# Window attention with its products on four 64x64 tiles, the exponential behind the transposes, and the maximum subtracted on GpSimd

**Profile.** One profiled execution on the slowest core, in us unless ns is written; L12 is line 12 of the kernel. 1 busy time (PEld: TensorE's weight loads), 2 busy tenths in 40 slices (PEclk: granted clock), 3 DMA queues, 4 the chain that ended last, 5 costly groups with the idle time before them and its releaser, 6 DMA issues.

```text
span 234.8 us, 6311 instructions
## 1 busy us (share of the span) xinstructions
PE 217.2 (93%) x2296; PEld 163.0 (69%) x2296; DVE 194.1 (83%) x447; ACT 169.1 (72%) x317; POOL 36.1 (15%) x99
## 2 busy tenths in 40 slices
PE   2586999999999999999999999999997999999993
PEld 1365567777767766777676776666776888888882
DVE  0697687989888789779779879899999999999961
ACT  2434787776896786696596675997797787878782
POOL 8999000101000000000000000000111222221200
PEclk9997999999999999999999999999999999999998
DMA  6779600000000000000000000000002332323244
GB/s 145 144 151 217 114 4 3 0 0 3 0 3 0 3 0 0 0 0 0 0 0 0 0 4 0 3 0 4 1 14 59 65 80 56 79 55 86 48 92 89
DMA packets 35441, 8.94 MB, mean 38 GB/s; under 512 B 35344, under 2 KB 35408, under 8 KB 35424
## 3 DMA queue, kind: packets, MB, share of 16 engines
q1 hardware_dynamic: 34624, 8.61, 17.2%
q0 software_dynamic: 800, 0.11, 0.6%
HBM read 4.52 MB, written 4.19 MB: 37 GB/s over the span
## 4 chain that ended last, share of the span: by engine, by line
PE 77%; DVE 11%; ACT 4%; SPq 3%; issue 2%; DMA 1%; DVEq 0%; ACTq 0%
PE bank L382 13%; PE bank L408 8%; PE bank L368 7%; PE bank L390 6%; PE bank L531 6%; PE bank L397 6%; PE bank L423 6%; PE bank L362 6%; PE bank L510 5%; PE bank L499 4%; PE bank L417 3%; PE bank L519 3%; DVE score_bias L788 3%; PE bank L491 2%; DVE x1n L889 2%; SPq L250 2%
## 5 line engine op out<-in xcount | busy, mean ns | idle before, releaser
L317 POOL COPY x_raw<-image 128x32 f32 (+3 forms) x48 | 14.0, 331 | 186.1 <-PE bank L519 155.7
L620 ACT ACTIVATE k_bd<-bank,bias_k_bd,head_mask 128x512 f32<-128x512 f32 x32 | 23.1, 773 | 25.7 <-PE bank L368 25.7
L382 PEld LDWEIGHTS bank<-k_bd,q_t 64*64 64x64 f32 x512 | 27.2, 133 | 12.9 <-issue 11.8
L382 PE MATMUL bank<-k_bd,q_t 64*64 64x128 f32 x512 | 34.9, 276 | 0.0
L976 DVE TENSOR_TENSOR h_bd<-bank,bias_h 64x512 f32<-64x512 f32 x32 | 22.0, 687 | 3.9 <-PE bank L499 2.8
L854 DVE TENSOR_TENSOR probs<-bank,score_bias 128x512 f32<-128x512 f32 x32 | 22.0, 688 | 3.8 <-PE bank L382 2.8
L889 DVE TENSOR_SCALAR x1n<-image,rstd,shift 128x16 f32<-128x16 f32 (+3 forms) x96 | 24.6, 330 | 0.4
L863 DVE TENSOR_TENSOR probs<-probs,row_max 128x512 f32<-128x512 f32 x32 | 22.1, 692 | 1.1
L861 DVE TENSOR_REDUCE row_max<-probs 128x8 f32<-128x512 f32 x32 | 21.8, 681 | 0.6
L408 PE MATMUL bank<-v_bd,probs_t 128*64 128x66 f32 x512 | 22.0, 228 | 0.3 <-ACT probs_t L638 0.2
L408 PEld LDWEIGHTS bank<-v_bd,probs_t 128*64 128x64 f32 x512 | 17.7, 137 | 5.7 <-issue 4.7
(11 more groups left out here) (97 smaller groups left out, 397.7 us busy)
## 6 DMA issues: line engine op xcount, KB each, us to landing
x_in<-in_x_dram SPq DMA_DIRECT2D x28, 128.0 KB, 3.0
out_dram<-y_out SPq DMA_DIRECT2D x28, 128.0 KB, 2.0
x_in<-in_x_dram SPq DMA_DIRECT2D x8, 64.0 KB, 2.2
out_dram<-y_out SPq DMA_DIRECT2D x8, 64.0 KB, 1.6
rel_run<-in_L_conv_rel_pos_dram SPq DMA_DIRECT2D x4, 28.2 KB
bias_qkv<-in_L_conv_b_qkv_dram POOLq DMA_DIRECT2D x6, 0.2 KB, 2.4
w_qkv_bd<-in_L_conv_W_qkv_dram SPq DMA_DIRECT2D x2, 48.0 KB, 2.3
bias_fg<-in_L_conv_bf_dram POOLq DMA_DIRECT2D x4, 0.0 KB, 2.6
```

What stands on the lines that cost most here:

```text
L382: last = pe.matmul(by_window[b * Q:(b + 1) * Q, n // 2, n % 2], q_t[u][rows, w * Q:(w + 1) * Q], k_bd[u][rows, w].rearrange("c h k -> c (h ...
L620: act.activation(k_bd[u][:, :, h], bank[K_BANK][:, :].rearrange("p (w k) -> p w k", k=Q), ACT.Identity, bias=bias_k_bd[:, h:h + 1], scale= ...
```

**Timings so far.**

- time, median of three: 236.97 us (236.71 to 236.99)
- span of the profiled execution: 234.8 us
- PE (TensorE) busy: 217.2 us, 93%
- DVE (VectorE) busy: 194.1 us, 83%
- ACT (ScalarE) busy: 169.1 us, 72%
- POOL (GpSimd) busy: 36.1 us, 15%
- chain of waits, share on PE: 77%

**Task.**

```python
def window_attention(x):                     # WS = 8, SHIFT = 4, 2 heads of 32
    x = jnp.roll(x, (-SHIFT, -SHIFT), axis=(1, 2))
    xw = windows_of_8x8(x)                   # b, 64 windows, 64 tokens, 64 channels
    q, k, v = split(xw @ W_qkv + b_qkv)
    sim = einsum('bwphc,bwqhc->hbwpq', q, k) * scale + rel_pos[:, ri, rj]
    sim = where(shift_mask, -inf, sim)
    out = einsum('hbwpq,bwqhc->bwphc', softmax(sim), v) @ W_out + b_out
    return jnp.roll(back_to_image(out), (SHIFT, SHIFT), axis=(1, 2))

def row_attention(x):
    f, g, h = x @ Wf + bf, x @ Wg + bg, x @ Wh + bh
    attn = sigmoid(einsum('bhik,bhjk->bhij', f, g))
    return einsum('bhij,bhjo->bhio', attn, h)

x = x + window_attention(group_norm(x))      # 32 groups
x = x + row_attention(group_norm(x))
```

**Modification.**

- Queries, keys and the projection run as 64x64 tiles of 256 columns on all four quarters of the array, in place of one 512-column product with block-diagonal weights. The scores use all four quarters too, in place of the two diagonal ones. Both halves of a chunk's scores are now one group, and the PSUM banks are laid out anew.
- The shifted scores are transposed first. The exponential then reads the transposed scores from PSUM and writes the probabilities, so the separate pass before the transposes is gone.
- GpSimd subtracts the maximum, and it normalizes the chunks from the third on (three parts each). It no longer copies the residual.
- The image is stored by row and column. A chunk is moved in by one pass; the normalization into windows, and the residual added back, have three parts each. The normalized input of the row stage is one pass in place of six, and its residual is transposed from the image directly.
- The loops are unrolled, weighing and projection lie one step later in the pipeline, and the values have three buffers.

The diff, cut to its core:

```diff
...
+        qk_bank = ps("qk_bank", [P, 2, 512])
+        o1_bank = ps("o1_bank", [P, 512])[:, :]
+        s_bank = ps("s_bank", [P, 2, 512])
+        pt_bank = ps("pt_bank", [P, 2, 512])
+        o0_bank = ps("o0_bank", [P, 512])[:, :]
+        v_bank, ot_bank, proj_bank = s_bank[:, 0], o1_bank, pt_bank
+        o_bank = (o0_bank, o1_bank)
+        xt_bank = (pt_bank[:, 0], pt_bank[:, 1], o0_bank, o1_bank)
...
+            def normalize(i):
+                u, pair = i % 2, i // ROWS
+                pool.wait_ge(gn_step, GN_STEPS * (pair + 1))
+                pool.wait_ge(v_done, i - 1)
+                for src, dst in windows(chunk(image, i), xn[u][:, :]):
+                    pool.tensor_scalar(dst, src, rstd[0][:, pair:pair + 1], shift[0][:, pair:pair + 1],
+                                       ALU.mult, ALU.add).then_inc(xn_ready, 1)
+            def shift_scores(i, half):
+                pool.wait_ge(max_ready, 2 * i + half + 1)
+                p = scores_s[i % 2][:, half]
+                pool.tensor_tensor(p, p, row_max[i % 2][:, half].unsqueeze(2).to_broadcast([P, NW, Q]),
+                                   ALU.subtract).then_inc(s_shifted, 1)
+            normalize(2)
+            for half in range(2):
+                shift_scores(0, half)
+            for i in range(CHUNKS - 1):
+                if i + 3 < CHUNKS:
+                    normalize(i + 3)
+                for half in range(2):
+                    shift_scores(i + 1, half)
...
+            def queries_keys(i):
+                if i < FIRST:
+                    pe.wait_ge(xn_first, XN_PARTS * (i + 1))
+                else:
+                    pe.wait_ge(xn_ready, XN_PARTS * (i + 1 - FIRST))
+                if i:
                     pe.wait_ge(q_moved, i)
...
+                    pe.wait_ge(k_moved, HEADS * i)
+                for t in range(2):
+                    for n in range(2):
+                        for b in range(2):
+                            half, rows = (n + b) % 2, slice(b * C, (b + 1) * C)
+                            last = pe.matmul(qk_bank[half * HALF:(half + 1) * HALF, b, t * HT:(t + 1) * HT],
+                                             w_qkv_bd[rows, t, rows], xn[i % 2][rows, half * HT:(half + 1) * HT],
+                                             start=True, stop=True)
+                last.then_inc(qk_done, 1)
+            def scores(i):
                 pe.wait_ge(q_moved, i + 1)
                 pe.wait_ge(k_moved, HEADS * (i + 1))
-                if not first:
-                    pe.wait_ge(s_moved, 2 * (i - 1) + half + 1)
+                if i:
+                    pe.wait_ge(s_moved, 2 * i)
+                    pe.wait_ge(v_moved, 2 * (i + 1))
                 pe.nop(nofuse=True)
-                by_window = bank[S_BANK[half]][:, :].rearrange("p (t2 h w2 k) -> p t2 w2 h k", t2=2, h=HEADS, w2=2)
+                by_window = s_bank[:, :, :].rearrange("p half (t2 h w2 k) -> p half t2 w2 h k", t2=2, h=HEADS, w2=2)
                 for n in range(WP):
...
+                    for m in range(2):
+                        for half in range(2):
+                            b, rows = (m + half) % 2, slice(half * HALF, (half + 1) * HALF)
+                            last = pe.matmul(by_window[b * Q:(b + 1) * Q, half, n // 2, n % 2],
+                                             q_t[i % 2][rows, b, n], k_bd[i % 2][rows, b, n], start=True, stop=True)
                 last.then_inc(s_done, 1)
-            def values(i, u):
-                pe.wait_ge(k_moved, HEADS * (i + 1))
...
+            def transpose_scores(i, half):
+                pe.wait_ge(s_shifted, 2 * i + half + 1)
+                if i >= 2:
+                    pe.wait_ge(x1_done, X1_PARTS * (i - 1))
+                else:
+                    pe.wait_ge(xt_moved, CHUNKS - LOADS)
+                for n in range(2 * HEADS):
+                    last = pe.transpose(pt_bank[:, half, n * P:(n + 1) * P],
+                                        scores_s[i % 2][:, half, 2 * n:2 * n + 2].rearrange("p w2 k -> p (w2 k)"), ident[:, :])
+                last.then_inc(pt_done, 1)
+            def weigh_values(i, half):
+                pe.wait_ge(v_moved, 2 * i + 2)
                 pe.wait_ge(exp_done, 2 * i + half + 1)
...
+                if i:
+                    pe.wait_ge(o_ready, 2 * i - 1)
+                by_window = o_bank[half][:, 0:NW * DS].rearrange("p (w2 b h d) -> p w2 b h d", w2=2, b=2, d=DS)
                 for h in range(HEADS):
                     for b in range(2):
-                        at = (b * HEADS + h) * 2 * DS
                         for t2 in range(2):
...
+                            last = pe.matmul(by_window[t2 * Q:(t2 + 1) * Q, :, b, h],
+                                             probs_t[i % 2][:, half, t2 * HEADS + h, b * Q:(b + 1) * Q],
+                                             v_bd[i % V_BUFS][:, 2 * half + t2, b, h], start=True, stop=True)
                 last.then_inc(pv_done, 1)
-            def transpose_o(i, u):
...
+            def project(i):
                 pe.wait_ge(ot_moved, i + 1)
...
+                for m in range(2):
+                    for half in range(2):
+                        b, rows = (m + half) % 2, slice(half * HALF, (half + 1) * HALF)
+                        last = pe.matmul(proj_bank[b * C:(b + 1) * C, half, 0:HT], w_o[rows, rows], o_t[i % 2][rows, b],
+                                         start=True, stop=True)
+                last.then_inc(proj_done, 1)
...
+            for i in range(CHUNKS - 2):
+                queries_keys(i + 2)
+                if i < LOADS:
+                    if i:
+                        pe.wait_ge(o_ready, 2 * i - 1)
+                    else:
+                        pe.wait_ge(v_moved, 2)
+                    transpose_x(CHUNKS - LOADS + i)
+                transpose_scores(i, 0)
+                scores(i + 1)
...
+                transpose_scores(i, 1)
+                if i:
+                    transpose_o(i - 1)
+                values(i + 2)
...
+                weigh_values(i, 0)
+                if i:
+                    pe.wait_ge(exp_done, 2 * i + 2)
+                    project(i - 1)
+                weigh_values(i, 1)
...
+                act.activation(chunk(image, loaded(i)), x_bank(i), ACT.Identity).then_inc(xt_moved, 1)
...
+            def exponentials(i, half):
                 act.wait_ge(pt_done, 2 * i + half + 1)
-                act.activation(probs_t[u][:, half].rearrange("p t q -> p (t q)"), bank[PT_BANK[half]][:, :],
-                               ACT.Identity).then_inc(pt_moved, 1)
...
+            for i in range(CHUNKS - 2):
+                move_qk(i + 2)
+                if i < LOADS:
+                    move_x(CHUNKS - LOADS + i)
+                exponentials(i, 0)
+                exponentials(i, 1)
+                if i:
+                    move_o(i - 1)
...
+                move_values(i + 2)
...
+            def normalize(i):
+                for src, dst in windows(chunk(image, i), xn[i][:, :]):
+                    dve.tensor_scalar(dst, src, rstd[0][:, 0:1], shift[0][:, 0:1], ALU.mult, ALU.add).then_inc(xn_first, 1)
+            def add_bias(i, half):
+                if half == 0:
+                    dve.wait_ge(s_done, i + 1)
+                other = 0 if i % ROWS == 0 else 1
+                bias = score_bias[:, other, half].rearrange("p t2 h w2 k -> p (t2 h w2 k)")
+                dve.tensor_tensor(scores_s[i % 2][:, half].rearrange("p w k -> p (w k)"), s_bank[:, half], bias,
                                   ALU.add).then_inc(s_moved, 1)
-            def shift_scores(i, u, half):
+            def find_max(i, half):
                 dve.wait_ge(s_moved, 2 * i + half + 1)
...
+                dve.tensor_reduce(row_max[i % 2][:, half], scores_s[i % 2][:, half], AX_X, ALU.max).then_inc(max_ready, 1)
...
+            def add_residual(i):
                 dve.wait_ge(proj_done, i + 1)
...
+                x1 = chunk(image, i).rearrange("p (i x) -> p i x", x=W)
+                proj = proj_bank[:, :, 0:HT].rearrange("p a (i x) -> p a i x", x=HW)
+                for into, of in ((x1[:, :, SHIFT:HW + SHIFT], proj[:, 0]),
+                                 (x1[:, :, HW + SHIFT:W], proj[:, 1, :, 0:HW - SHIFT]),
+                                 (x1[:, :, 0:SHIFT], proj[:, 1, :, HW - SHIFT:HW])):
+                    dve.scalar_tensor_tensor(out=into, in0=of, scalar=bias_o[:, :], in1=into,
+                                             op0=ALU.add, op1=ALU.add).then_inc(x1_done, 1)
             def x1_statistics(i):
...
+                dve.wait_ge(x1_done, X1_PARTS * (i + 1))
+                dve.bn_stats(stats[1][:, i], chunk(image, i)).then_inc(x1_stats, 1)
+            def normalize_x1(i):
+                pair = i // ROWS
+                dve.tensor_scalar(x1n[i % 2][:, :].rearrange("p (s r x) -> p s r x", s=2, x=W),
```

(150 more changed lines are left out.)

544 lines of the change are left out of this document (171 added, 373 removed).

**Outcome.** Faster: a run takes 11.3% less time than it did.

The kernel after takes 210.01 us (median of four runs, 209.74 to 210.14), beside 236.84 us for the kernel before on the same chip. The ratio is 0.8868, with a 95% interval of 0.8856 to 0.8881: 11.3% less time, 26.8 us. The profiled execution has a span of 208.0 us, beside 234.8.

The account below looks back on a forecast made before the run. TensorE was taken to bound the kernel; some 14 window steps at 1.8 us save 25 us, the transition's 2 us gain offsets 2 us of fill and drain, so 237 - 25 = 212 us, range 205 to 226.

Parts of the forecast that it names:

- strongest way to lose: Window step: quarters sharing rows don't overlap, TensorE keeps 8.4 us, GpSimd's subtraction comes late; about 242 us, chance of slower 0.09.
- 0.9 us off the scores: Window step, TensorE: scores on four quarters side by side take 0.61 us per half instead of 1.09.
- 1.4 us off queries, keys and projection: Window step, TensorE: four quarters of 256 columns take half of a 512-column product's 1.02 us, saving 1.4 us.
- the work of a step that it expected: Window step, TensorE: the floor falls from 8.40 to about 6.1 us.
- half a microsecond for waits and hand-offs: Window step: hand-offs, and projection and weighing waiting on ScalarE, lift the floor of 6.1 us to 6.6 us.
- The relief of VectorE: Window step: VectorE loses 1.9 us of subtractions and normalization, regains some 0.3 us for the residual, from 7.00 to about 5.4.
- 14 steps at 1.8 us: Window steps summed: some 14 steps, each 1.8 us shorter, give 25 us.
- 2 us for the row stage's normalized input: Transition to the row stage: one pass in place of six for x1n gives about 2 us.
- 2 us for filling and draining a longer pipeline: Fill and drain: the longer pipeline takes about 2 us back.
- 1.2 to 2 us were assumed: Window step, GpSimd: 1.2 to 2 us per two-input subtraction, 3.4 to 5 us of work with the normalization, hidden by the pipeline.

**Why the prediction was right.**

The prediction was 212 us with a range of 205 to 226; the kernel after takes 210.01 us, and before it took 236.84. The main cause: TensorE sets the window step of the attention before and after, and putting the queries, keys, scores and projection on all four 64x64 quarters of the array cut its work per step from 8.40 to 6.44 us. With only queries, keys and scores taken back to the old shapes the kernel took 233.0 us with a step of 8.02 us, though VectorE and ScalarE kept all their relief. The other half of the cause is that this relief keeps TensorE free of waits: with only the subtraction given back to VectorE the step was 7.30 us.

The quarters do overlap. The prediction's strongest way to lose was that quarters sharing rows would not run side by side. The same 32 records of the scores, 64x64 weights and 128 columns each, take 1.90 us on the two diagonal quarters and 1.04 us on four. The Trainium skill ("TensorEngine Tiling (Array Packing)", Key Properties) says that different tiles can execute their weight loads and products in parallel; the trace agrees, at 1.83 times here.

The terms of TensorE. The prediction took 0.9 us off the scores, by the pace of the value product (0.61 us for sixteen records); they went from 2.05 to 1.04, so 1.0, of which 0.15 is the merging of two groups into one, since the merged group takes 1.90 on two quarters. It took 1.4 us off queries, keys and projection, by halving; these went from 1.05 + 0.86 + 0.86 = 2.77 us to 1.03 + 0.59 = 1.62, so 1.15. That term was too large. At the old pace of 0.86 us for 512 columns, half is an estimate of 0.86 us for queries and keys and 0.43 for the projection; each of the two groups took some 0.16 us more, and why is not shown. The prediction left every other group as it was; the values' products and the transposes of the scores grew by 0.25 us together, and another transpose lost 0.05. So the work of a step that it expected, 6.1 us, came out at 6.44.

The step above that work. The prediction added half a microsecond for waits and hand-offs, 6.6 us in all. The trace shows none: TensorE is busy for 6.44 of 6.44 us. The two errors, work too low by 0.3 us and waits too high by 0.5, partly cancel, by luck.

The relief of VectorE. The prediction sized the work rightly (some 5.4 us per step, measured 5.19) but put no time on it. It buys time only together with the quarters. In the kernel before, giving the subtraction to GpSimd alone made it slower, 241.65 us (ratio 1.0187): VectorE's work fell to 5.7 us per step, TensorE's products stayed as they were, and GpSimd's longer pass (1.04 to 1.28 us for 0.69) came late for the transposes. In the kernel after, giving it back to VectorE costs 16.5 us (226.5 us), with a step of 7.30 us: the residual then comes too late for the bank that the next transposes write. With all of GpSimd's tasks back on VectorE the quarters leave 5 of the 26.8 us (231.5 us). So the gains don't add: the quarters of queries, keys and scores are worth 23 us on top of the relief (17.8 of them between the first and the last projection), the subtraction on GpSimd 16.5 us on top of the quarters, and either nearly alone gives 5 us or less.

The exponential behind the transposes takes 1.3 us of ScalarE's work out of every step, and not one steady step got shorter by it: with the old order the step is 6.45 us. With the old order the kernel took 213.8 us, 4 us more. Two of these lie in the two steps where ScalarE also loads the square root's table and then the exponential's again, 1.28 us each; the rest is not shown.

The sum. The prediction had 14 steps at 1.8 us, 25 us. From first to last projection there are 15 intervals, and they gave 28.7 us, 1.9 each. It had 2 us for the row stage's normalized input, one pass in place of six, in the transition: the stretch from the last projection to the second value product went from 5.64 to 5.50 us, so nothing there, and 1.2 us came in the row steps and the end behind it. That step of the prediction missed. It gave back 2 us for filling and draining a longer pipeline; the first projection alone came 3.3 us later. These misses cancel to 2 us, which is luck too: the mechanism was right, and the closeness of 212 to 210 is not evidence for each term.

What stays open: how the 3.3 us of the start divide. The clock is hardly among them. From 20 to 34 us the granted clock was 0.78 in the kernel after and 0.88 in the one before; with the exponential in its old place it was 0.88 again, and the first projection still came at 46.5 us, beside 46.3. What is left is the deeper pipeline, with one more stage of work ahead of the first projection; no run took it apart, and none tests the deeper pipeline, the unrolled loops or the third buffer of the values alone.

**What to carry to other kernels.**

Where one engine is full in every step, read which of its instructions leave part of it unused, and change those first: block-diagonal products and diagonal quarters kept half of TensorE's array at work on zeros or idle. Then move other engines' work until none of them closes a loop longer than the new step, and look for that loop (here residual, bank, transposes, scores), not for the busiest engine: 6.46 us of VectorE's work made a step of 7.30. Moving work from an engine that isn't the limit to a slower one can cost time, as it did here in the kernel before (236.5 to 241.7 us).

**What the runs showed of the hardware.**

GpSimd was faster at this than the prediction allowed: in the kernel after, a subtraction of 128x512 float32 with a broadcast second input takes 1.04 us, beside VectorE's 0.69, where 1.2 to 2 us were assumed. What GpSimd takes depends on what VectorE does beside it. The groups of GpSimd in steady steps of the kernel after, and of the kernel with the subtraction on VectorE:

```profile
L337 POOL TENSOR_TENSOR scores_s<-scores_s,row_max 128x512 f32<-128x512 f32 x11 | 11.3, 1043 | 18.0 <-DVE row_max L827 18.0
L331 POOL TENSOR_SCALAR xn<-image,rstd,shift 128x448 f32<-128x448 f32 x5 | 3.6, 717 | 0.0
```

```profile
L331 POOL TENSOR_SCALAR xn<-image,rstd,shift 128x448 f32<-128x448 f32 x6 | 6.7, 1116 | 25.9 <-PE s_bank L412 25.9
```

The same normalization takes 0.72 us beside VectorE passes that read at most one tile from SBUF, and 1.12 us where VectorE's subtraction, with both inputs in SBUF, runs beside it. The Trainium skill ("SBUF — State Buffer", Who interferes with whom) states that a VectorE instruction with two SBUF inputs contends with GpSimd's reads, and that one with at most one doesn't, outside VectorE's 2-port modes; both rows agree. In the kernel before with GpSimd subtracting, nearly every second subtraction took 1.28 us in place of 1.04. From 60 to 150 us, VectorE's normalization of 128x512, a pass with one SBUF input, ran beside the start of every subtraction that took 1.28 us and beside none of the others, so a pass with one SBUF input can hold GpSimd up too. The move therefore gave GpSimd the subtraction and at the same time took away the VectorE pass beside which GpSimd was slowest.

A wait that comes back in every step can cost more than its length, through TensorE's clock. With the normalization placed last in VectorE's step, TensorE stood idle 2 to 3 us per step. Two steady steps in which the granted clock stayed at 1.00 took 8.5 us; in most others it fell, in one to a mean of 0.83, between its two levels of 1.2 and 2.4 GHz, and that step took 10.2 us. The 32 records of the scores took 1.9 us in it, where they take 1.0 at full clock. The kernel took 269.65 us. With the same work in another order, and TensorE idle for 0.8 us per step, the clock stayed at 1.00 from the first projection to 170 us, and the kernel took 231.5 us.
